# Fetching the targets' input rows at the end of the sort phase of a four-block GNN kernel

**Profiler page.** The page is one execution under the profiler, slowest core; times in us unless marked ns, Lnnn a source line. Parts: engine busy times, 40 slices in busy tenths (PEclk is TensorE's granted clock), DMA queues, the critical chain, the costliest instruction groups (busy, mean ns, idle before and its releaser), DMA issues. The chain is left out here.

```text
span 4018.4 us, 53995 instructions
## 1 busy us (share of the span) xinstructions
PE 3134.9 (78%) x14556; PEld 1865.7 (46%) x14556; DVE 2937.9 (73%) x9357; ACT 2555.2 (64%) x5201; POOL 2483.4 (62%) x2392
## 2 busy tenths in 40 slices
PE   5788977689988977888399977887888787878730
PEld 1455544445555644556244434445555444445420
DVE  6877879566767868878734448888888888888850
ACT  0577866987777646777344436776776776776620
POOL 1788742886766857668233217667667667657666
PEclk8999988889999988899699989999989998999865
DMA  2234354344544532225223323333333333333321
GB/s 67 70 100 108 106 187 160 130 158 142 160 142 147 172 102 58 58 74 158 79 91 112 101 73 121 108 107 124 105 104 123 107 109 121 106 105 120 92 76 41
DMA packets 277344, 444.19 MB, mean 111 GB/s; under 512 B 68133, under 2 KB 105175, under 8 KB 276786
## 3 DMA queue, kind: packets, MB, share of 16 engines
q1 hardware_dynamic: 204850, 321.10, 23.6%
q0 software_dynamic: 72192, 119.64, 11.2%
HBM read 222.39 MB, written 219.37 MB: 110 GB/s over the span
## 5 line engine op out<-in xcount | busy, mean ns | idle before, releaser
L2270 POOL DMA_INDIRECT hop_V<-hop_table,g_row x980 | 994.5, 1015 | 489.9 <-issue 293.8
L1509 POOL DMA_INDIRECT layer_V<-table,g_row x294 | 302.3, 1028 | 136.7 <-issue 84.7
L1805 POOL DMA_INDIRECT gcn_V<-table,g_row x294 | 301.9, 1027 | 121.2 <-issue 97.8
L2318 DVE TENSOR_TENSOR_SCAN hop_agg<-g_follows,hop_agg,hop_ps 128x512 f32<-128x512 uint8 x250 | 316.9, 1268 | 26.9 <-PE hop_ps L2293 26.3
L2331 DVE SCALAR_TENSOR_TENSOR hop_rows<-hop_ps,g_mix,YT 128x128 f32<-128x128 f32 x1000 | 277.7, 340 | 70.5 <-PE hop_ps L2293 69.7
L641 ACT ACTIVATE all_A_xn<-all_A_x,all_L_nm,all_L_rs 128x128 f32<-128x128 f32 x492 | 202.0, 483 | 135.2 <-DVE all_L_nm L734 133.9
L2293 PE MATMUL hop_ps<-w_ident,hop_V 128*128 128x128 f32 x1000 | 171.2, 301 | 130.2 <-DMA hop_V<-hop_table,g_row 130.1
L641 ACT ACTIVATE all_D_xn<-all_C_out,all_L_nm,all_L_rs 128x128 f32<-128x128 f32 x492 | 201.4, 483 | 18.0 <-DVE all_L_nm L734 17.8
L2293 PEld LDWEIGHTS hop_ps<-w_ident,hop_V 128*128 128x128 f32 x1000 | 124.8, 153 | 184.5 <-DMA hop_V<-hop_table,g_row 169.5
L2293 PE MATMUL hop_ps<-w_ident,hop_agg 128*128 128x128 f32 x1000 | 172.3, 301 | 48.3 <-DVE hop_agg L2318 48.0
L641 ACT ACTIVATE all_E_o<-all_D_out,all_L_nm,all_L_rs 128x128 f32<-128x128 f32 x492 | 201.7, 487 | 11.4 <-DVE all_L_nm L734 11.4
(11 more groups left out here) (559 smaller groups left out, 9613.0 us busy)
## 6 DMA issues: line engine op xcount, KB each, us to landing
hop_table<-hop_rows SPq DMA_DIRECT2D x225, 256.0 KB
layer_mean<-mean SPq DMA_DIRECT2D x100, 256.0 KB
all_A_x<-in_x SPq DMA_DIRECT2D x98, 256.0 KB, 2.7
out<-all_E_o SPq DMA_DIRECT2D x98, 256.0 KB
table<-pre_all_tap SPq DMA_DIRECT2D x75, 256.0 KB
table<-layer_em SPq DMA_DIRECT2D x75, 256.0 KB, 2.7
hop_V<-hop_table,g_row POOLq DMA_INDIRECT x980
xd<-layer_sx SPq DMA_DIRECT2D x50, 256.0 KB, 2.4
```

Source lines behind the costliest of these rows:

```text
L1509: pool.indirect_dma_start(V[q % LV][:, t * D:(t + 1) * D], None, T[l], bass.IndirectOffsetOnAxis(index[:, k:k + 1], 0), bounds_check=slots ...
L1805: pool.indirect_dma_start(V[q % GV][:, t * HG:(t + 1) * HG], None, T[4 + p], bass.IndirectOffsetOnAxis(g["row"][:, k:k + 1], 0), bounds_ch ...
L2270: pool.indirect_dma_start(V[q % HV][:, t * D:(t + 1) * D], None, table(p), bass.IndirectOffsetOnAxis(g["row"][:, k:k + 1], 0), bounds_chec ...
L2318: steps.mark("run", dve.tensor_tensor_scan(agg[q % HA][:], follows[:, span_of(q % NCH)], bank(q)[:], before, ALU.mult, ALU.add))
```

**Old kernel.**

| what | value |
|---|---|
| time, median of 3 (lowest to highest) | 4025.48 us (4023.62 to 4029.68) |
| profiled execution: its time / its span | 4020.26 us / 4018.4 us |
| PE busy | 3134.9 us (78%) |
| DVE busy | 2937.9 us (73%) |
| ACT busy | 2555.2 us (64%) |
| POOL busy | 2483.4 us (62%) in 2392 instructions |
| hops' own scans on DVE (`hop_agg`), 250 | 316.9 us, 1268 ns each |
| hops' own row mixes on DVE (`hop_rows`), 1000 | 277.7 us, 340 ns each |
| hops' gathers on POOL (`hop_V`), 980 | 994.5 us, 1015 ns each; idle before them 489.9 us |

**Computes.**

```python
deg = jnp.maximum(segment_sum(ones, dst), 1.0); deg_isqrt = deg ** -0.5
h = relu(_layernorm(x)); x = x + _L0_gnn_ref(h, ...)   # 4 layers: elu(mean_by_dst(X[src]) @ Wrel + b + X @ Wroot)
h = relu(_layernorm(x)); x = x + _L1_gnn_ref(h, ...)   # 3 GCN convolutions, 32 wide, with self loops
h = relu(_layernorm(x)); x = x + _L2_gnn_ref(h, ...)   # edge MLP 256 -> 256 -> 256 -> 128, mean by target, node MLP
h = relu(_layernorm(x)); x = x + _L3_gnn_ref(h, ...)   # 10 hops: h = 0.9 * norm * sum_by_dst((h * norm)[src]) + 0.1 * h0
return x
```

**Change tried.** The 98 gathers from `x` by `g["dst"]` and the 25 stores to `xd` move from the layers phase to the prelude, behind the step `cl` that makes `g["dst"]`. They use a ring of three buffers there. The layers phase loads each chunk of `xd` with one plain DMA on SP in their place. The node-row fetches of the sort share one semaphore for two chunks. The ring of `rows3` has three buffers, not four. The ticks are 26, 18, 15, 1, 70, not 26, 20, 15, 1, 68, and the due length of the layers' first part is 40, not 160. In the edge pass and the hops, most operations on the 25th chunk cover its 2 filled tiles and not 4.

```diff
+def filled(c):
+    return len(tiles_in(c)) * P
...
-HR4, HT = 4, 3
+HR4, HT, PX = 4, 3, 3
...
-            g.add("pr", c, "dve", 0.25, due, [("gf", t)])
+            g.add("pr", c, "dve", 0.25, due, [("gf", tiles_of(c | 1)[-1] if c < NCH - 1 else t)])
...
+        for t in tiles_in(c):
+            g.add(f"gx{t}", c, "pool", 1.3, SORT_END + 90.0 + 5.0 * c, [("cl", 0), ("xs0", c - PX)], 2.5)
+        g.add("xs0", c, "sp", 0.06, SORT_END, [(f"gx{tiles_in(c)[-1]}", c)], 2.6)
...
+            def x_store0(c):
+                sp.wait_ge(sx_in[c % PX], arrived(c, PX))
+                sp.dma_start(chunk_rows(xd, c), sx[c % PX][:]).then_inc(sx_out[c % PX], 16)
...
+            def fetch_x(c, t):
+                if t == 0:
+                    if c == 0:
+                        wait(pool, "cl", 0)
+                    elif c >= PX:
+                        pool.wait_ge(sx_out[c % PX], 16 * (c // PX))
+                k = c * TPC + t
+                pool.indirect_dma_start(sx[c % PX][:, t * D:(t + 1) * D], None, a["x"],
+                                        bass.IndirectOffsetOnAxis(g["dst"][:, k:k + 1], 0),
+                                        bounds_check=nodes_bound, oob_is_err=False).then_inc(sx_in[c % PX], 16)
...
 # layers_graph
-        for t in tiles_in(c):
-            g.add(f"gx{t}", c, "pool", 1.3, due - 10, [("sxn", c - SX), ("xs0", c - SX)], 2.5)
-        g.add("xs0", c, "sp", 0.06, due, [(f"gx{tiles_in(c)[-1]}", c)], 2.6)
-        add_norm(g, c, due, (f"gx{tiles_in(c)[-1]}", c), 5, "s")
+        g.add("sl", c, "sp", 0.06, due - 10, [("sxn", c - SX)], 3.0)
+        add_norm(g, c, due, ("sl", c), 5, "s")
...
-LV, LM, LA, LE, LX, LR = 6, 4, 4, 4, SX, 4
+LV, LM, LA, LE, LX, LR = 6, 4, 4, 4, SX, 3
...
 # edge pass and hops, for instance
-                steps.mark("run", dve.tensor_tensor_scan(agg[q % HA][:], follows[:, span_of(q % NCH)], bank(q)[:], before,
+                n = filled(q % NCH)
+                steps.mark("run", dve.tensor_tensor_scan(agg[q % HA][:, 0:n], follows[:, span_of(q % NCH, 0, n)],
+                                                         bank(q)[:, 0:n], before,
                                                          ALU.mult, ALU.add))
...
-                for t in range(TPC):
+                for t in tiles_in(c):
...
-TICKS = [26, 20, 15, 1, 68]
-LENGTHS = [600.0, [160.0, 140.0, 150.0, 150.0, 170.0], [140.0, 140.0, 170.0], 430.0, 140.0]
+TICKS = [26, 18, 15, 1, 70]
+LENGTHS = [600.0, [40.0, 140.0, 150.0, 150.0, 170.0], [140.0, 140.0, 170.0], 430.0, 140.0]
```

More of the change, by code:

```diff
@@ L941, in prelude_graph, with prelude @@
         g.add("ct", c, "dve", 0.6, due, [("bl", 0)])
+        for t in tiles_in(c):
+            g.add(f"gx{t}", c, "pool", 1.3, SORT_END + 90.0 + 5.0 * c, [("cl", 0), ("xs0", c - PX)], 2.5)
+        g.add("xs0", c, "sp", 0.06, SORT_END, [(f"gx{tiles_in(c)[-1]}", c)], 2.6)
     stream_graph(g, stream, even_due(length, stream.ticks, -20.0))
     return g
-def prelude(nc, a, w, g, c, YT, stream_of, pairs, mean_out, inv_out, flat, length):
+def prelude(nc, a, w, g, c, YT, stream_of, pairs, mean_out, inv_out, flat, xd, length):
     BF = mybir.dt.bfloat16
@@ L991, in prelude @@
         nodes_out, scattered, near_in = sem("nodes_out"), sem("scattered"), sem("near_in")
-        fetched = [sem(f"fetched{q}") for q in range(NCH)]
+        fetched = [sem(f"fetched{q}") for q in range(-(-NCH // 2))]
         flat_out, bc_in, inv_stored = sem("flat_out"), sem("bc_in"), sem("inv_stored")
         mean_stored = [sem(f"mean_stored{k}") for k in range(2)]
+        sx = ring("sx", PX, [P, CH])
+        sx_in, sx_out = ([sem(f"{n}{k}") for k in range(PX)] for n in ("sx_in", "sx_out"))
         block = ctx.enter_context(nc.Block())
@@ L1043, in _ @@
             steps.run({"ns": nodes_store, "near": near_load, "fs": flat_store, "bl": spread, "is": inv_store,
-                       "ms": mean_store, **stream_sync(sp, stream)})
+                       "ms": mean_store, "xs0": x_store0, **stream_sync(sp, stream)})
             sp.wait_ge(inv_stored, 16)
+            for k in range(PX):
+                sp.wait_ge(sx_out[k], 16 * len(range(k, NCH, PX)))
             for k in range(2):
@@ L1058, in fetch @@
                                         bass.IndirectOffsetOnAxis(src_c[:, t:t + 1], 0),
-                                        bounds_check=nodes_bound, oob_is_err=False).then_inc(fetched[t // TPC], 16)
+                                        bounds_check=nodes_bound, oob_is_err=False).then_inc(fetched[t // (2 * TPC)], 16)
             def scatter(t):
@@ L1067, in scatter @@
                                         bounds_check=bound, oob_is_err=False).then_inc(scattered, 16)
+            def fetch_x(c, t):
[8 more added lines that the diff above has]
+                                        bounds_check=nodes_bound, oob_is_err=False).then_inc(sx_in[c % PX], 16)
             pool.wait_ge(ready, 1)
-            steps.run({"gf": fetch, "sc": scatter, **stream_gpsimd(pool, stream, src_c, nodes_bound)})
+            steps.run({"gf": fetch, "sc": scatter, **{f"gx{t}": (lambda c, t=t: fetch_x(c, t)) for t in range(TPC)},
+                       **stream_gpsimd(pool, stream, src_c, nodes_bound)})
         @block.tensor
@@ L1228, in own_rows @@
                 ts = slice(tiles_of(q)[0], tiles_of(q)[-1] + 1)
-                dve.wait_ge(fetched[q], 16 * len(tiles_of(q)))
+                dve.wait_ge(fetched[q // 2], 16 * sum(t // (2 * TPC) == q // 2 for t in range(SORTED)))
                 linked(dve.scalar_tensor_tensor(out=tmp[:, ts], in0=found[:, ts], scalar=0.0, in1=own[:, ts],
@@ L1323, in _ @@
             dve.memset(stream.b["L_st"][:], 1.0)
+            for tile in sx:
+                dve.memset(tile[:], 0.0)
             dve.memset(src_r[:], 0)
@@ L1395, in layers_graph @@
         else:
-            g.add("xl", q, "sp", 0.06, due - 15, [("xs", q - LX), ("xn", q - LX), ("xs0", NCH - 1), ("sxn", NCH - 1)], 3.0)
+            g.add("xl", q, "sp", 0.06, due - 15, [("xs", q - LX), ("xn", q - LX), ("sxn", NCH - 1)], 3.0)
             g.add("x", q, "dve", 0.69, due, [("tx", q), ("xl", q)])
@@ L1431, in layer_passes @@
         steps = stream.steps = Steps(nc, ctx, "layer", layers_graph(stream, lengths).order())
-        sx_in, sx_out = sems("sx_in", SX), sems("sx_out", SX)
+        sx_in = sems("sx_in", SX)
         v_in, m_in, row_out = sems("v_in", LV), sems("m_in", LM), sems("row_out", LE)
@@ L1441, in _, with x_load0 @@
         def _(sp):
-            def x_store0(c):
-                sp.wait_ge(sx_in[c % SX], arrived(c, SX))
-                sp.dma_start(chunk_rows(xd, c), sx[c % SX][:]).then_inc(sx_out[c % SX], 16)
+            def x_load0(c):
+                wait(sp, "sxn", c - SX)
+                sp.dma_start(sx[c % SX][:], chunk_rows(xd, c)).then_inc(sx_in[c % SX], 16)
             def mean_load(q):
@@ L1460, in x_load @@
                     wait(sp, "sxn", NCH - 1)
-                    for k in range(SX):
-                        sp.wait_ge(sx_out[k], 16 * len(range(k, NCH, SX)))
                 sp.dma_start(xr[c % LX][:], chunk_rows(xd, c)).then_inc(x_in[c % LX], 16)
@@ L1473, in store3 @@
                 sp.dma_start(chunk_rows(T[4], c), rows3[c % LR][:]).then_inc(row3_out[c % LR], 16)
-            steps.run({"xs0": x_store0, "ml": mean_load, "store": store, "xl": x_load,
+            steps.run({"sl": x_load0, "ml": mean_load, "store": store, "xl": x_load,
                        "xs": x_store, "store3": store3, **stream_sync(sp, stream)})
-            for k in range(SX):
-                sp.wait_ge(sx_out[k], 16 * len(range(k, NCH, SX)))
             for k in range(LE):
@@ L1488, in _ @@
         def _(pool):
[L1489 to L1498, removed]
+            slots, sources = pool.to_reg(2 * NE - 1), pool.to_reg(NE - 1)
             def gather(q, t):
@@ L1511, in gather @@
                                         bounds_check=slots if l else sources, oob_is_err=False).then_inc(v_in[q % LV], 16)
-            steps.run({**{f"gx{t}": (lambda c, t=t: fetch(c, t)) for t in range(TPC)},
-                       **{f"gv{t}": (lambda q, t=t: gather(q, t)) for t in range(TPC)},
+            steps.run({**{f"gv{t}": (lambda q, t=t: gather(q, t)) for t in range(TPC)},
                        **norm0.gpsimd(pool, steps, w, "s"), **norm3.gpsimd(pool, steps, w)})
@@ L1673, in _ @@
                        **norm0.vector(dve, steps, lambda c: sx[c % SX],
-                                      lambda c: dve.wait_ge(sx_in[c % SX], arrived(c, SX)), "s"),
+                                      lambda c: dve.wait_ge(sx_in[c % SX], 16 * (c // SX + 1)), "s"),
                        **norm3.vector(dve, steps, lambda q: xr[(q - Q3) % LX], lambda q: wait(dve, "x", q)),
@@ L1965, in edge_graph @@
     for q in range(NCH):
-        due = q * length / NCH
+        due, part = q * length / NCH, filled(q) / CH
         for t in tiles_in(q):
@@ L1971, in edge_graph @@
```

(52 more changed lines are left out.)

**Outcome.** The kernel needs nearly the same time, 0.16% less.

The changed kernel takes 4019.68 us (median of 20 runs, 4007.73 to 4026.29) against 4025.91 us before (20 runs, 4020.23 to 4030.89). The ratio is 0.9984, with a 95% interval of 0.9977 to 0.9991. That is 0.16% faster, within the 0.2% that the prediction calls no change. The profiled execution took 4019.29 us, with a span of 4017.5 us.

A forecast was written before the change was run, and what follows sets the result against it. POOL's gathers were taken to set the layers' opening, then ACT and PE; PE bounds the edge pass, DVE is busiest in the hops. 45 - 107 - 8 + 5 = -65 us gives 3960 us, range 3915 to 4000.

The forecast's parts named there:

- no change: Whole kernel: a time within 0.2% of the one before, given a chance of 0.02.
- +45 us for the prelude: Prelude: 98 gathers from 586 us, 128 us, plus about 20 us of stream roots and fetches; end near 735 to 740.
- -107 us for the layers phase: Layers' first part and layer 0: without the gathers bound by ACT and PE, 317 us become about 210.
- a gap of 100 us: End of the prelude: POOL nearly idle from the index at about 586 us to near 690, hiding the gathers' rest.
- The small terms: Edge pass -8 us, from half a chunk of 25; hops +5 us, from two more ticks and the half chunk.
- The strongest way to a slower time: Prelude grows 90 us, PE-bound layers give back 50, two ticks cost hops 21 each: 4060 us; slower had chance 0.04.
- the narrow chunk's 8 and 12 us: The half chunk of 25 takes 8 us off the PE-bound edge pass and 12 us off the hops.

**Why the prediction was wrong.**

The forecast was 3960 us, 65 us faster; the measured change is 6 us, from 4025.9 to 4019.7. The main cause: moving the 98 gathers of the targets' input rows removed no time that the runs resolve, because the move costs the prelude about as much as it saves in the layers phase. With everything else of the change kept and the gathers put back, the kernel took 4015.5 us; against that kernel the move makes the prelude 69.9 us longer and the layers phase 64.2 us shorter. With the gathers left out altogether the changed kernel took 3967.9 us, 52 us less. So much of the gathers' 128 us runs in the open at their new place too.

Both large terms of the forecast were mis-sized, +45 us for the prelude and -107 us for the layers phase. A "tick" below is 512 rows of the rest of the nodes, worked beside the edges' part; `TICKS` shares them out among the phases.

- **The prelude: +45 us, since a gap of 100 us at its end was to hide the rest of the 128 us of gathers.** The step failed in its size: the phase grew by 74.6 us. The mechanism was seen rightly, POOL would set the end, but four sizes were off or missing. The sort's index came 5 us later (588.2, not 583.0 us), and it did so with the gathers put back too (587.7 us), so they are not the reason. One gather was held for 13.8 us while DVE compared the whole edge list, a 13.5 us instruction. The kernel before has the same comparison, but no wait for it, since POOL was idle there. The stream's powers and fetches on POOL took 25 us, not 20, with the waits for them. And 11.5 us lie between the last gather's end and the first gather of the next phase, in which the last rows land, their store is made and the barrier passes; the forecast compared the end of one with the start of the other. Together with the 128 us of gathers that gives 590 + 128 + 13 + 25 + 11.5, which is 768 us.
- **The layers phase: -107 us, all from its first part and layer 0.** The phase shrank by 75.1 us. The new length of the first part and layer 0 was forecast as about 210 us and measured 213.3 us (768.4 to 981.7). The base was wrong: 317 us were taken from round window edges, 693 to 1010, but layer 0's gathers ended and layer 1's began at 996.1 us, so the base was 302 us. And the saving was not kept: the three later layers took 496.9 us instead of 483.0. The old stretch of gathers had carried 6 ticks beside them, the new first part carries 1, and 11 ticks fall on the later layers, not 10, although the phase has two fewer. At equal ticks the comparison is cleaner: with the gathers put back the first part and layer 0 took 301.4 us with 10 ticks, and the later layers 473.0 us with 8. So the move saved 88 us and 24 us of it came back, 8 us for each of three displaced ticks. With three ticks moved out of the phase it shrank by 10.6 us for each, with two brought back from the hops it grew by 9.3 us for each: its length follows the engines' work, of which the gathers were only a part.
- **What was not asked:** which work is left to run beside the moved gathers. The last tick in the prelude ends at 704.8 us, and from 700 to 756 us PE, ACT and DVE together have 5 us of work. Moving two ticks into the prelude at the same pace took another 11.5 us off (4008.2 us), with 8.4 us more prelude and 21.3 us less layers. That is 7 us below the kernel with the gathers put back, but the two intervals touch, and the same ticks were not tried without the moved gathers. Moving three ticks without stretching the due times did not help (4024.6 us): they went ahead of the end of the sort and put it off by 41 us.
- **Not the cause: the clock after the idle stretch.** PE's mean granted clock in the layers' first part is 0.59 after 64 us of idling. In the kernel with the gathers left out PE idles for 7.9 us there, the clock is 0.57, and the phase is no shorter (714.8 us against 710.2).
- **The small terms.** The edge pass was forecast 8 us shorter, from one half of a chunk of 25, and is 6.1 us shorter. The hops were forecast 5 us longer, from two more ticks and the narrow chunk, and are 6.2 us longer in the traces; but the hops of the other kernels with 70 ticks lie between 1488 and 1497 us, so that size is no better known than to 5 us. The stretch read as the edge pass, 1990 to 2455 us, ran 59 us into the hops, whose first gather is at 2395.8 us: the pass has PE busy for 386.6 of 413 us, and the term stands.
- **The strongest way to a slower time** was told as a prelude 90 us longer, a layers phase that gives back only 50 us and two ticks that cost the hops 21 us each, 4060 us in all. It had the right parts, a prelude longer by 75 us and a layers phase that gives back less, though its own terms add up to more: 90, -50 and twice 21 are +82 us, or +62 us with the narrow chunk's 8 and 12 us taken off, 4087 us. A chance of 0.02 for no change was far too low, as the two large terms, +45 and -107 us, each had an error of 30 us in the same direction.

Without the gathers the changed kernel's prelude is still 18.6 us longer than before (712.4 against 693.8 us). Of these, 4.7 us are there with the gathers put back too (698.5 us), and come with the later index. Another 9.3 us are a later end of the ticks' work (705.3 against 696.0 us), in a changed fixed order on DVE, and 4.6 us lie between that end and the next phase. Why the index is later, and whether the order alone makes the 9.3 us, stays open.

**What to carry to other kernels.**

Work moved into the idle time of an engine in another phase hides only as long as the other engines still have work beside it; ask where each of them runs dry, and move work for all of them, or the new place can be as exposed as the old. Before a stretch is priced as "bound by this engine", count what else ran under it, since that work does not vanish but loads the next stretch. Where a list scheduler spreads work by due times, a changed number of pieces needs a changed length too, or the pieces crowd where time is dear.

**What the runs showed of the hardware.**

While DVE ran the comparison of two 12,799-column f32 inputs in SBUF (13.48 us), the POOL instruction that started beside it did not end until DVE was through. An indirect gather that started 0.6 us after the comparison took 13.78 us instead of 1.00, and with two ticks moved a power of 128 x 16 elements that started 0.4 us after it took 15.89 us instead of 2.94. The gathers that were already 0.6 to 0.7 us under way in these two kernels when the comparison started took their usual 1.01 us. Cut into 25 comparisons back to back, 15.14 us in all, they held a gather for 15.78 us: POOL did not get in between the parts. The Trainium skill, SBUF — State Buffer, section "Who interferes with whom", states that a DVE instruction with two SBUF inputs contends with a GpSimd instruction that reads SBUF, since its second input comes through the shared read interface. The traces agree for the power, whose inputs lie in SBUF, with the numbers above; the gather, which takes its row indices from SBUF, was held in the same way. The runs show the wait, not which interface it was for.
